# A state-space block on eight cores: one token tile of u*B as a product with a diagonal, laid out by DMAs, and a convolution's first step moved to GpSimd

## The chip, the cores and the metric

One Trainium2 chip, 8 cores, one program on all of them. The metric is the device time in microseconds of the slowest core. Engines are named as the profile names them: PE (TensorE), ACT (ScalarE), DVE (VectorE), POOL (GpSimd), SP (SyncE, which here only issues DMAs).

## The reference

The block adds a selective state-space layer and a linear layer with int4-quantised weights and a low-rank term to its input, all on the layer-normalised input.

```
xn = layernorm(x)                                    # x: 4 x 1024 x 256
xc = silu(conv1d(xn, conv_w, taps=4) + conv_b)       # per channel, causal
delta = softplus(xc @ Wd.T + bd)
B = xc @ Wb.T ; C = xc @ Wc.T                        # 16 states each
h[t] = exp(A * delta[t]) * h[t-1] + delta[t] * xc[t] * B[t]    # per channel and state
y[t] = sum over states of h[t] * C[t]
attn = (y * sigmoid(xn @ Wg.T + bg)) @ Wo.T + bo
q = clip(round(kernel / scale), -8, 7) * scale       # scale = max|kernel| / 7
ffn = xn @ q + bias + (xn @ a) @ b
out = x + attn + ffn
```

## The kernel before

Each sequence of 1024 tokens is shared by two cores, 512 tokens (T) each. A core has its own tokens (MAIN) and the 512 ahead of them (PREFIX); the prefix serves only to find the state at the start of the main part. Channels lie on the 128 partitions in two halves (h), tokens along the free axis; a token tile (tt) is 128 tokens, four per core. Everything is fp32. Each engine has one instruction list written out by hand, and semaphores tie the lists together.

**The head.** DVE and ACT normalise, PE transposes, and the convolution of the main part runs on DVE: main_first scales the own token, main_tap(h, k) adds the taps k = 0, 1, 2, in place in PSUM. ACT applies SiLU, PE projects delta, B and C. In between POOL makes the quantisation scales (scales()), WoT*0.5, the sum xb = x + bias, and u = delta*xc of the prefix; quantise() on DVE is three 128x512 steps behind POOL's scales and ACT's q_near.

**The state loop,** for n = 0 to 15:
- ACT: exponentials(n, h) make the decays of both parts, three states ahead; times_c(n-1) multiplies four token-major tiles of h by C; times_b_last(n+3) makes the token tiles of u*B that POOL leaves.
- POOL: times_b(n) makes the other token tiles of u*B (u_tok * bc_tok, a scalar per token, which lies on the partition there) and times_u_halves(n) multiplies the prefix decays by u.
- PE: turn_ub(n+1, h) transposes the four u*B tiles into a PSUM bank of the ring ub_ps, after the scan that used the bank; sum_states(n-2) adds h*C up; fill_b(n+2) spreads B over the partitions; in four states linear() adds the feed-forward product; turn_states(n) transposes the scanned states.
- DVE: start_state(n, h) sums the prefix into the first state h0, scan(n, h) runs the recurrence over 512 tokens.

A state so needs 28 transposes on PE, two start_state and two scans on DVE. The last state's products with C go through c_last and POOL's hc_last instead, then yg, project_out and the stores.

The tiles of u*B that ACT makes are set by one line:

```
return 2 if n == 1 else 0 if n % 4 == 1 else 1
```

## Time and profile before

| | |
|---|---|
| Runs | 105.0, 108.9, 110.44 us; median 108.9 |
| Profiled execution | 104.75 us, span of its slowest core 103.0 us |
| Spans of the eight cores | 101.9 to 103.0 us |
| Granted TensorE clock, core 0 | 0.966 of full speed over the span |
| Busy in the span | PE 90%, DVE 85%, ACT 80%, POOL 78% |

The page is of core 0, the slowest. Busy shares are means over the head (0 to some 42 us), the loop of states (to some 94 us) and the tail. The times of the trace count from the start of the span.

### The profile page before, as it was taken

To read this page: it belongs to the slowest core of one execution; us is meant where nothing else is said; L and a number is where in the kernel's file an instruction comes from. 1 tells how busy PE (TensorE), PEld (TensorE's weight loads), DVE (VectorE), ACT (ScalarE), POOL (GpSimd) and SP (SyncE) were. 2 spreads that over 40 slices of the span, in tenths; PEclk is the share of its full clock that TensorE was granted. 3 is DMA by queue.
4 is the path that set the end of the run, shared out by engine and by line. 5 is a ranking of instruction groups with operands and counts; after the bars stand their busy time and mean duration, and the time that the engine had idled before them with its cause. 6 is when DMAs were issued, how large, how long until landed. Compare 5 with 4: busy or idle time off the path is not lost.

```text
span 103.0 us, 2409 instructions; the slowest of 8 cores (101.9 to 103.0 us)
## 1 busy us (share of the span) xinstructions
PE 92.4 (90%) x588; PEld 71.4 (69%) x588; DVE 87.4 (85%) x162; ACT 82.2 (80%) x145; POOL 80.6 (78%) x111
## 2 busy tenths in 40 slices
PE   3999699989999999489889999999999998999690
PEld 1335453435998458369779999889999876889560
DVE  0257888999958968999999999999999989996771
ACT  0526868389997999999999999999999999967000
POOL 3033686882999999999999989999899999974600
PEclk9999999999855799999999999999999999999999
DMA  0989400000000000000000000000000000000005
GB/s 14 229 231 352 150 0 3 0 3 10 0 0 0 0 0 0 0 0 6 3 0 0 3 0 6 0 0 0 6 3 0 0 0 3 6 0 0 0 0 204
DMA packets 1948, 3.18 MB, mean 31 GB/s; under 512 B 256, under 2 KB 640, under 8 KB 1936
## 3 DMA queue, kind: packets, MB, share of 16 engines
q1 hardware_dynamic: 1488, 2.39, 7.7%
q10 hardware_dynamic: 448, 0.65, 2.1%
q8 instruction: 5, 0.08, 0.3%
q14 instruction: 7, 0.06, 0.2%
HBM read 2.51 MB, written 0.52 MB: 30 GB/s over the span
## 4 chain that ended last, share of the span: by engine, by line
PE 65%; DVE 11%; issue 9%; DMA 7%; ACT 2%; ACTq 2%; POOLq 1%; POOL 0%; DVEq 0%
PE banks L828 13%; PE banks L863 11%; PE banks L873 10%; PE banks L800 8%; DMA x_tok<-x 7%; PE banks L834 4%; PE banks L882 4%; PE banks L779 4%; PE banks L851 3%; DVE hist L664 2%; PE banks L787 2%; DVE acc L584 2%; PE banks L816 2%; PE banks L794 2%; ACTq L408 1%
## 5 line engine op out<-in xcount | busy, mean ns | idle before, releaser
L664 DVE TENSOR_TENSOR_SCAN hist<-exps,h,banks 128x512 f32<-128x512 f32 (+1 forms) x32 | 38.2, 1232 | 0.8 <-PE banks L828 0.5
L449 ACT ACTIVATE exps<-steps,a_col 128x1024 f32<-128x1024 f32 x32 | 35.7, 1197 | 0.0
L340 POOL TENSOR_TENSOR exps<-exps,u 128x1024 f32<-128x1024 f32 x13 | 30.8, 2371 | 1.3 <-ACT exps L449 1.2
L457 ACT ACTIVATE hc_tok<-banks,bc_tok 128x256 f32<-128x256 f32 x60 | 24.4, 530 | 1.4 <-PE banks L863 1.2
L648 DVE SCALAR_TENSOR_TENSOR exps<-exps,banks 128x512 f32<-128x512 f32 x32 | 20.5, 676 | 2.0 <-POOL exps L340 0.9
L346 POOL TENSOR_SCALAR ub_tok<-u_tok,bc_tok 128x256 f32<-128x256 f32 x47 | 21.8, 483 | 0.0
L828 PE MATMUL banks<-consts_sb,ub_tok 128*128 128x128 f32 x120 | 17.5, 276 | 2.9 <-issue 1.5
L828 PEld LDWEIGHTS banks<-consts_sb,ub_tok 128*128 128x128 f32 x120 | 13.0, 141 | 5.7 <-issue 5.5
L863 PE MATMUL banks<-consts_sb,hist 128*128 128x128 f32 x120 | 16.3, 274 | 0.3
L873 PE MATMUL banks<-consts_sb,hc_tok 128*128 128x128 f32 x120 | 15.2, 273 | 0.0
L863 PEld LDWEIGHTS banks<-consts_sb,hist 128*128 128x128 f32 x120 | 13.5, 141 | 1.7 <-issue 1.1
L873 PEld LDWEIGHTS banks<-consts_sb,hc_tok 128*128 128x128 f32 x120 | 13.5, 141 | 0.0
L800 PE MATMUL banks<-consts_sb,bp_tok 128*128 128x128 f32 x64 | 10.1, 283 | 0.9 <-DVE exps L648 0.9
L890 PE MATMUL banks<-warm 128*128 128x512 bf16 x28 | 9.1, 496 | 1.7 <-POOL warm L297 1.7
L800 PEld LDWEIGHTS banks<-consts_sb,bp_tok 128*128 128x128 f32 x64 | 7.8, 143 | 1.8 <-issue 1.8
L309 POOL TENSOR_TENSOR rstd<-var_eps,minus_half 128x2 f32<-128x2 f32 x4 | 2.8, 697 | 7.3 <-DVE neg_mean L572 7.3
L890 PEld LDWEIGHTS banks<-warm 128*128 128x128 bf16 x28 | 3.3, 121 | 6.6 <-issue 5.3
L779 PE MATMUL banks<-xc,WdT 128*128 128x512 f32 x16 | 7.3, 601 | 0.5 <-ACT xc L437 0.4
L335 POOL TENSOR_TENSOR exps<-exps,u 128x512 f32<-128x512 f32 x6 | 7.6, 1299 | 0.0
L467 ACT ACTIVATE ub_tok<-u_tok,bc_tok 128x256 f32<-128x256 f32 x13 | 7.1, 552 | 0.1
L563 DVE BATCH_NORM_STATS2 stats<-x_tok 128x6 f32<-128x256 f32 x8 | 3.0, 416 | 4.5 <-DMA x_tok<-x 4.5
L779 PEld LDWEIGHTS banks<-xc,WdT 128*128 128x128 f32 x16 | 2.9, 189 | 4.9 <-issue 4.8
(105 smaller groups left out, 122.0 us busy)
## 6 DMA issues: line engine op xcount, KB each, us to landing
x_tok<-x SPq DMA_DIRECT2D x2, 128.0 KB, 2.8
x_tok<-x ACTq DMA_DIRECT2D x2, 128.0 KB, 4.0
x_tok<-x SPq DMA_DIRECT2D x1, 256.0 KB, 5.8
kern_sb<-kern SPq DMA_DIRECT2D x1, 256.0 KB, 6.9
x_tok<-x ACTq DMA_DIRECT2D x1, 256.0 KB, 7.3
WdT<-wd_t SPq DMA_DIRECT2D x1, 256.0 KB, 7.3
WgT<-wg_t SPq DMA_DIRECT2D x1, 256.0 KB, 7.5
bias_sb<-bias SPq DMA_DIRECT2D x1, 256.0 KB, 7.7
```

Of the source, the lines that this page charges most:

```text
L340: nc.gpsimd.tensor_tensor(eu, eu, u[:, PREFIX], ALU.mult).then_inc(eu_ready, HALVES)
L346: ins = nc.gpsimd.tensor_scalar(ub_tok_slot(n)[:, tt], u_tok[:, tt], bc_tok[:, tt, n:n + 1], 0.0, ALU.mult, ALU.add)
L449: nc.scalar.activation(slot(n)[:, h], steps[:, h], ACT.Exp, scale=a_col[:, h, n:n + 1]).then_inc(exps_ready, 1)
L457: ins = nc.scalar.activation(hc_tok[:, n % HCS, tt], hT_ps[:, tt], ACT.Identity, scale=bc_tok[:, tt, STATE + n:STATE + n + 1])
L648: nc.vector.scalar_tensor_tensor(out=eu, in0=eu, scalar=1.0, in1=b_ps, op0=ALU.mult, op1=ALU.mult, accum_out=h0[:, n, h:h + 1]).then_inc(h ...
L664: nc.vector.tensor_tensor_scan(hist_slot(n)[:, h, tok], slot(n)[:, h, MAIN, tok], ub_ps(i)[:, tok], start, ALU.mult, ALU.add).then_inc(sca ...
L779: ins = nc.tensor.matmul(delta_ps(c, e), WdT[:, h, e * P:(e + 1) * P], xc[:, c, h], start=(h == 1), stop=(h == 0))
L800: ins = nc.tensor.transpose(to[:, tt * P:(tt + 1) * P], tok[:, tt, n:n + 1].broadcast_to([P, P]), ident[:])
L828: ins = nc.tensor.transpose(ub_ps(i)[:, tt * P:(tt + 1) * P], ub_tok_slot(n)[:, tt, h * P:(h + 1) * P], ident[:])
L863: ins = nc.tensor.transpose(hT_ps[:, tt, h * P:(h + 1) * P], hist_slot(n)[:, h, tt * P:(tt + 1) * P], ident[:])
L873: ins = nc.tensor.matmul(y_ps(j)[:, h, t * P:(t + 1) * P], hc_tok[:, n % HCS, 2 * j + t, h * P:(h + 1) * P], ident[:], is_transpose=True, ...
L890: nc.tensor.matmul(warm_ps, warm[:, 0:P], warm[:], start=True, stop=True)
```

## The change

Two parts.

In the states 5, 7, 9, 11, 13 and 15 (by_diag) the last token tile of u*B is no longer made by ACT or POOL. PE multiplies u_tok's tile by a 128x128 matrix with B on its diagonal (b_diag), which gives the transposed tile at once. SP lays these matrices out: a DRAM image of zeros gets the 128 values of B on its diagonal by a DMA of 128 single elements, and another DMA loads the image, 64 KB, into one of two slots of b_diag. A slot is loaded again when the state that used it has been turned. In these states ACT has no tile and POOL three; before, ACT had one tile in 7, 11 and 15 and none in 5, 9 and 13, where POOL had four.

In the head, the first step of half 0's main convolution goes from DVE to POOL (first_main), within scales() behind s_inv; DVE's second prefix tap stands ahead of the maximum, and ACT's second step of q_near ahead of SiLU of half 1.

```diff
+    DIAGS = 2
+    images = dram("images", [DIAGS, P, P], "Internal")
+        first_main = sb("first_main", [P, T])
+        b_diag = sb("b_diag", [P, DIAGS, P])
...
+        by_diag = range(5, STATE, 2)
         def tiles_of_act(n):
-            return 2 if n == 1 else 0 if n % 4 == 1 else 1
+            return 2 if n == 1 else 0 if n in by_diag else 1
+        def tiles_of_pool(n):
+            return TT - tiles_of_act(n) - (n in by_diag)
+        def diag_of(i):
+            return i % DIAGS, i // DIAGS + 1
+        def on_diagonal(i):
+            return bass.AP(images.tensor, i % DIAGS * P * P, [[P + 1, P], [1, 1]])
...
             sp.dma_start(WoT[:], wo_in).then_inc(wo_loaded, 16)
+            sp.wait_ge(diags_zero, 1)
+            sp.dma_start(images.rearrange("s p k -> p s k"), b_diag[:]).then_inc(images_zero, 16)
+            def lay_out(i):
+                slot, times = diag_of(i)
+                if times > 1:
+                    sp.wait_ge(diag_made[slot], 16 * (times - 1))
+                sp.dma_start(on_diagonal(i), bc_tok[:, TT - 1, by_diag[i]:by_diag[i] + 1],
+                             allow_slow_non_contiguous=True).then_inc(image_made[slot], 16)
+            sp.wait_ge(images_zero, 16)
+            sp.wait_ge(bc_ready, 1)
+            lay_out(0)
+            lay_out(1)
+            for i in range(len(by_diag)):
+                slot, times = diag_of(i)
+                if times > 1:
+                    sp.wait_ge(ub_turned, HALVES * by_diag[i - DIAGS])
+                sp.wait_ge(image_made[slot], 16 * times)
+                sp.dma_start(b_diag[:, slot], images[slot]).then_inc(diag_made[slot], 16)
+                if i + DIAGS < len(by_diag):
+                    lay_out(i + DIAGS)
...
+            nc.gpsimd.memset(b_diag[:], 0.0).then_inc(diags_zero, 1)
...
                 nc.gpsimd.tensor_tensor(s_inv, s0, minus_one[:], ALU.pow).then_inc(inverse_ready, 1)
+                pool.wait_ge(copied_act, 3)
+                nc.gpsimd.tensor_scalar(first_main[:], own_tokens(MAIN, 0), col(TAP + PAD, 0), 0.0, ALU.mult, ALU.add
+                                        ).then_inc(first_made, 1)
...
-                for tt in range(TT - tiles_of_act(n)):
+                for tt in range(tiles_of_pool(n)):
...
-                for tt in range(TT):
+                for tt in range(TT - (n in by_diag)):
                     ins = nc.tensor.transpose(ub_ps(i)[:, tt * P:(tt + 1) * P],
                                               ub_tok_slot(n)[:, tt, h * P:(h + 1) * P], ident[:])
+                if n in by_diag:
+                    slot, times = diag_of(by_diag.index(n))
+                    pe.wait_ge(diag_made[slot], 16 * times)
+                    pe.wait_ge(u_tok_ready, PAIRS)
+                    ins = nc.tensor.matmul(ub_ps(i)[:, (TT - 1) * P:T], u_tok[:, TT - 1, h * P:(h + 1) * P],
+                                           b_diag[:, slot], start=True, stop=True)
```

On PE, around the turn of state 5. Before (L863 is turn_states, L828 turn_ub, L873 sum_states, L800 fill_b):

```order
34 L863 MATMUL banks<-consts_sb,hist 128x128 x8
35 L828 MATMUL banks<-consts_sb,ub_tok 128x128 x8
36 L873 MATMUL banks<-consts_sb,hc_tok 128x128 x8
37 L800 MATMUL banks<-consts_sb,bp_tok 128x128 x4
38 L851 MATMUL banks<-Wff,xn 128x256 x2
```

And in the changed kernel (L927 is turn_states, L886 and L892 turn_ub, L937 sum_states):

```order
34 L927 MATMUL banks<-consts_sb,hist 128x128 x8
35 L886 MATMUL banks<-consts_sb,ub_tok 128x128 x3
36 L892 MATMUL banks<-b_diag,u_tok 128x128
37 L886 MATMUL banks<-consts_sb,ub_tok 128x128 x3
38 L892 MATMUL banks<-b_diag,u_tok 128x128
39 L937 MATMUL banks<-consts_sb,hc_tok 128x128 x8
```

One transpose of each half has become a product with the diagonal; the order around it is the same. The same stands in the other five states.

On DVE, in the convolution of the head. Before:

```order
22 L695 TENSOR_REDUCE mx<-banks 128x1
23 L584 SCALAR_TENSOR_TENSOR acc<-banks,consts_sb,acc 128x510
24 L584 SCALAR_TENSOR_TENSOR acc<-banks,consts_sb,acc 128x511
25 L596 TENSOR_SCALAR banks<-banks,consts_sb 128x512
26 L603 SCALAR_TENSOR_TENSOR banks<-xn,consts_sb,banks 128x512
27 L596 TENSOR_SCALAR banks<-banks,consts_sb 128x512
28 L603 SCALAR_TENSOR_TENSOR banks<-xn,consts_sb,banks 128x512 x5
```

And changed:

```order
22 L637 SCALAR_TENSOR_TENSOR acc<-banks,consts_sb,acc 128x510
23 L755 TENSOR_REDUCE mx<-banks 128x1
24 L637 SCALAR_TENSOR_TENSOR acc<-banks,consts_sb,acc 128x511
25 L649 TENSOR_SCALAR banks<-banks,consts_sb 128x512
26 L661 SCALAR_TENSOR_TENSOR banks<-xn,consts_sb,banks 128x512 x2
27 L661 SCALAR_TENSOR_TENSOR banks<-xn,consts_sb,first_main 128x512
28 L661 SCALAR_TENSOR_TENSOR banks<-xn,consts_sb,banks 128x512 x3
```

One of the two scales (L596) is gone, the tap of half 0 reads first_main, and the second prefix tap stands ahead of the maximum.

On ACT, around the exponentials of state 11. Before, and then changed:

```order
52 L541 COPY linear_sb<-banks 128x512
53 L457 ACTIVATE hc_tok<-banks,bc_tok 128x256 x4
54 L449 ACTIVATE exps<-steps,a_col 128x1024 x2
55 L467 ACTIVATE ub_tok<-u_tok,bc_tok 128x256
56 L457 ACTIVATE hc_tok<-banks,bc_tok 128x256 x4
57 L449 ACTIVATE exps<-steps,a_col 128x1024 x2
```

```order
50 L594 COPY linear_sb<-banks 128x512
51 L510 ACTIVATE hc_tok<-banks,bc_tok 128x256 x4
52 L502 ACTIVATE exps<-steps,a_col 128x1024 x2
53 L510 ACTIVATE hc_tok<-banks,bc_tok 128x256 x4
54 L502 ACTIVATE exps<-steps,a_col 128x1024 x2
```

The tile of u*B (L467) behind the exponentials of state 11 is gone, as in 7 and 15; the exponentials of state 12 follow one instruction earlier.

## Rows read from the trace of the kernel before

**Rows 1.** Spans and mean granted TensorE clock of the cores, core 6.
```profile
core 6: 102.5 us, clock 1.000
```

**Rows 2.** Windows of core 0: length, busy us of each engine, PEclk, DMA.
```profile
25.70:38.70 13.00, 13.00 (x60) 9.91 (x59) 10.50 (x18) 12.26 (x17) 12.65 (x14) 0.74 0.00 0
42.40:94.40 52.00, 48.54 (x401) 44.41 (x402) 50.82 (x87) 50.53 (x92) 48.82 (x55) 1.00 0.01 2
```

**Rows 3.** Timeline of DVE in the loop: start, length, instruction, idle time before.
```profile
61.86 2.45 DVE L664 TENSOR_TENSOR_SCAN hist<-exps,h,banks 128x512 f32<-128x512 f32 x2 [0.28 <-PE banks L828]
64.23 0.66 DVE L648 SCALAR_TENSOR_TENSOR exps<-exps,banks 128x512 f32<-128x512 f32 x1
...
67.79 0.66 DVE L648 SCALAR_TENSOR_TENSOR exps<-exps,banks 128x512 f32<-128x512 f32 x1
...
75.21 0.69 DVE L648 SCALAR_TENSOR_TENSOR exps<-exps,banks 128x512 f32<-128x512 f32 x1 [0.21 <-POOL exps L340]
...
79.14 0.69 DVE L648 SCALAR_TENSOR_TENSOR exps<-exps,banks 128x512 f32<-128x512 f32 x1 [0.17 <-POOL exps L340]
...
83.30 0.69 DVE L648 SCALAR_TENSOR_TENSOR exps<-exps,banks 128x512 f32<-128x512 f32 x1 [0.49 <-POOL exps L340]
...
90.58 0.67 DVE L648 SCALAR_TENSOR_TENSOR exps<-exps,banks 128x512 f32<-128x512 f32 x1
```

**Rows 4.** Timeline of POOL around state 12.
```profile
76.67 2.36 POOL L340 TENSOR_TENSOR exps<-exps,u 128x1024 f32<-128x1024 f32 x1 [0.19 <-ACT exps L449]
79.01 1.85 POOL L346 TENSOR_SCALAR ub_tok<-u_tok,bc_tok 128x256 f32<-128x256 f32 x4
```

**Rows 5.** Timeline of ACT, one iteration of its loop.
```profile
72.80 1.65 ACT L457 ACTIVATE hc_tok<-banks,bc_tok 128x256 f32<-128x256 f32 x4
74.22 2.30 ACT L449 ACTIVATE exps<-steps,a_col 128x1024 f32<-128x1024 f32 x2
76.30 0.61 ACT L467 ACTIVATE ub_tok<-u_tok,bc_tok 128x256 f32<-128x256 f32 x1
76.70 1.68 ACT L457 ACTIVATE hc_tok<-banks,bc_tok 128x256 f32<-128x256 f32 x4
```

**Rows 6.** Chain that ended last: start, length, what.
```profile
25.21 1.71 PE banks L794 x16
...
62.19 0.87 PE banks L873 x8
...
96.62 3.71 PE banks L882 x16
```

**Rows 7.** Timelines of the head: ACT, then PE, DVE and POOL.
```profile
15.67 1.07 ACT L427 COPY xn<-banks 128x512 f32<-128x512 f32 x2 [1.21 <-PE banks L760]
...
20.71 0.69 ACT L437 ACTIVATE xc<-banks,consts_sb 128x512 f32<-128x512 f32 x1 [1.82 <-DVE banks L603]
...
21.54 3.67 PE L779 MATMUL banks<-xc,WdT 128*128 128x512 f32 x8 [0.36 <-ACT xc L437]
...
22.11 1.34 DVE L615 SCALAR_TENSOR_TENSOR q_res<-q_near,sc,kern_sb 128x512 f32<-128x512 f32 x1
23.55 0.75 DVE L618 SCALAR_TENSOR_TENSOR q_res<-q_near,sc,q_res 128x512 f32<-128x512 f32 x1
...
30.63 1.29 DVE L642 TENSOR_TENSOR banks<-u,banks 128x512 f32<-128x512 f32 x2 [0.85 <-PE banks L800]
...
15.45 0.19 POOL L320 CAST scale_hi<-sc 128x1 bf16<-128x1 f32 x1
...
18.76 0.62 POOL L362 TENSOR_SCALAR WoT<-WoT 128x512 f32<-128x512 f32 x1
...
20.54 2.35 POOL L366 TENSOR_TENSOR xb<-x_tok,bias_sb 128x1024 f32<-128x1024 f32 x1 [0.47 <-POOL bias_sb L364]
25.14 2.50 POOL L370 TENSOR_TENSOR u<-delta_p,xc 128x512 f32<-128x512 f32 x2 [2.25 <-ACT delta_p L442]
```

**Rows 8.** DMA issues: count, KB each, median us to landing.
```profile
out<-xn_tok SPq DMA_DIRECT2D x2, 128.0 KB, 2.0
```

More of the change, by code:

```diff
@@ L176, in build_program @@
         conv_link = sem("conv_link")
+        first_made = sem("first_made")
         conv_done = sem("conv_done")
@@ L197, in build_program @@
         ub_act = sem("ub_act")
+        diags_zero = sem("diags_zero")
+        images_zero = sem("images_zero")
+        image_made = [sem(f"image_made{i}") for i in range(DIAGS)]
+        diag_made = [sem(f"diag_made{i}") for i in range(DIAGS)]
         ub_turned = sem("ub_turned")
@@ L495, in _ @@
                                  ).then_inc(q_near_ready, 1)
-            silu(MAIN, 1)
             act.wait_ge(q_near_ready, 1)
             nc.scalar.activation(q_near[:], q_near[:], ACT.Identity, bias=rounder[:, 1:2]).then_inc(q_near_ready, 1)
+            silu(MAIN, 1)
             silu(MAIN, 0)
@@ L590, in prefix_tap, with main_first @@
                     ins.then_inc(conv_done_dve, 1)
-            def main_first(h):
-                sums = xT_ps(MAIN, h)
-                dve.wait_ge(copied_act, 3 - h)
-                link(nc.vector.tensor_scalar(sums, sums, col(TAP + PAD, h), None, ALU.mult))
+            def main_first():
+                sums = xT_ps(MAIN, 1)
+                dve.wait_ge(copied_act, 2)
+                link(nc.vector.tensor_scalar(sums, sums, col(TAP + PAD, 1), None, ALU.mult))
                 return steps_of_conv[0]
             def main_tap(h, k, last):
-                dve.wait_ge(conv_link, last)
                 sums = xT_ps(MAIN, h)
+                if (h, k) == (0, 0):
+                    dve.wait_ge(first_made, 1)
+                    dve.wait_ge(copied_act, 3)
+                else:
+                    dve.wait_ge(conv_link, last)
                 ins = nc.vector.scalar_tensor_tensor(out=sums, in0=conv_tokens(MAIN, h, k), scalar=col(TAP + k, h),
-                                                     in1=sums, op0=ALU.mult, op1=ALU.add)
+                                                     in1=first_main[:] if (h, k) == (0, 0) else sums,
+                                                     op0=ALU.mult, op1=ALU.add)
                 if k < PAD - 1:
@@ L693, in _ @@
             prefix_tap(0)
+            prefix_tap(1)
             dve.wait_ge(max_rows, 1)
             nc.vector.tensor_reduce(mx[:, 1:2], max_ps, AX.X, ALU.max).then_inc(max_all, 1)
-            prefix_tap(1)
             prefix_tap(2)
-            at1 = main_first(1)
+            at1 = main_first()
             dve.wait_ge(pads_ready, 1)
             at1 = main_tap(1, 0, at1)
-            at0 = main_first(0)
             at1 = main_tap(1, 1, at1)
-            at0 = main_tap(0, 0, at0)
+            at0 = main_tap(0, 0, None)
             main_tap(1, 2, at1)
```

## The prediction

> **What bounds the kernel now.** I started at the spans and clocks. Core 0, the slowest, has 103.0 us; core 6 has 102.5 at a full clock [rows 1], so the lower clock of core 0 costs little. The windows [rows 2] show the state loop, 52 us with PE busy 48.5, DVE 50.8, ACT 50.5 and POOL 48.8: no engine has more than 3.5 us to give, and a busy share does not tell which one sets the pace. The order of DVE's work does [rows 3]. Its undisturbed state takes 3.56 us, from start_state at 64.23 to that at 67.79. Seven states on from 64.23, state 8, would be 24.9 us, and state 15 starts at 90.58, after 26.35. So 1.43 us of waits are left there, all for POOL's times_u: start_state comes 0.30, 0.37 and 0.60 later than 3.56 would bring it in states 11, 12 and 13, and 0.16 in the two after. One more wait is for PE, before the scan of state 7, 0.28. POOL [rows 4] takes 2.34 for times_u and 0.46 for each tile of times_b (1.85 for four): 3.73 with three tiles, 4.19 with four. ACT [rows 5] takes 1.42 for four times_c, 2.08 for two exponentials and 0.40 for one tile of u*B: 3.90 with a tile, 3.50 without. Both average more than DVE's 3.56, have used up their lead by state 11, and POOL in turn waits for ACT's exponentials (0.19 us in state 12).
>
> PE's rate comes from the chain of work that ended last [rows 6]: 8 transposes in 0.87 us, 0.109 each; the 16 records of the eight 32-column fp32 products in 1.71, 0.107 each; the 16 of the eight 256-column ones in 3.71, 0.232 each. A true fp32 product shows as two records, a transpose as one. A state is 28 transposes, 3.05 us.
>
> The head is bound by DVE's convolution and then by PE. ACT waits 1.82 us for the third tap of half 1, PE 0.36 for the SiLU behind it, and from there PE runs with hardly a gap into the loop, with DVE waiting for it (0.85 at 30.63) [rows 7].
>
> **The change, part by part.**
>
> *Work taken off ACT and POOL.* ACT loses one tile in states 7, 11 and 15, 3 x 0.40 = 1.20 us. POOL loses one in states 5, 9 and 13, 3 x 0.46 = 1.39 us. Both come to 3.7 per state from 5 on, still above DVE's 3.56, so waits shrink but do not all go. I followed the three engines forward. POOL's tile of state 5 goes into POOL's own lateness from the head (below). ACT's tile of state 7 gives nothing: behind it stands times_c(4), which needs PE's turn_states(4), late by a linear(). ACT's tile of state 11 brings the exponentials of 12 to 14 forward by 0.3 to 0.4. POOL's tile of 9 is cut short by ACT's exponentials, that of 13 counts whole. Counted without the head, start_state of 11 comes at 75.28 (75.21 before), of 12 at 78.97 (79.14), of 13 at 82.72 (83.30), of 15 at 89.99 (90.58). So 0.59 us is gained, PE's price in states 5 and 7 already in it. The tile of 15 lies behind all exponentials and is worth nothing.
>
> *Diagonal products.* In six states two transposes become two fp32 products of 128 columns, 12 in all. No row has that shape. From below: two records at 0.107, the 32-column rows, 0.214. From above: the whole 256-column product, 0.464. I take 2 x 0.109 = 0.218, as a record of twice the columns takes 0.232, so half of them should be bound by the same 0.109 as a transpose. Surplus 0.109 each (bounds 0.105 and 0.355), 1.31 us of PE in total. Most of it lies in PE's own waits for scans, 0.2 to 0.5 per state without linear(). On the path is one in state 5 (half 1) and one in state 7 (half 0), where two linear() of 0.87 us have put PE behind: 0.22, and that scan of state 7 waits for it. In state 11 PE is behind too, but the scan there has 0.4 us left. The last one, state 15 half 1, stands ahead of turn_states(14), times_c(14), c_last and POOL's hc_last: 0.11 on the path to the end.
>
> *The images.* Six writes of 128 single elements and six loads of 64 KB, all on SP's queue, where nothing is queued behind but the stores of the output, due after 100 us. The first needs bc_tok, which stands ahead of first_times_b (30.63), and is due at the turn of state 5, three states before state 8 at 64.23, near 52. A later load waits for the turn of the state four before, so it has nearly four states, some 14 us, and its image is written ahead of that. The stores of 128 KB here landed in 2.0 us [rows 8]. Bounds for a leg are nothing and, with 128 separate pieces, some multiple of 2.0; I take 2 to 4 and cost it at nothing. The cover is 14 us; what exceeds it would stop PE in odd states. The Trainium skill, "DMA: Bandwidth & Descriptors", Specifications, says that pieces below 512 B make the DMA engine read, modify and write; no row of this case has a 4-byte piece, and by that rule a leg is slower but still one round trip, so the sum stays. The 128 KB of zeros stands behind WoT in the queue, after the loads that the head waits for.
>
> *The head.* DVE loses one 128x512 scale to POOL and one tap moves ahead of the maximum. main_first still waits for ACT's copy, which is the first of two begun at 15.67 (1.07 both), so it starts at 16.3, not earlier. From there, at the 0.66 of independent and the 0.86 of dependent steps that L603's rows have, the taps come at 17.2, 18.0, 18.7 (half 0), 19.4, 20.0 and 20.9. The third tap of half 1 ends at 20.1, 0.5 us earlier than now (SiLU at 20.71), its SiLU at 20.9, and PE, free at 21.18, goes straight on: 0.36 us, the whole of PE's wait, is gained and no more, since PE is then the late one. first_main on POOL starts at 16.85 and takes 0.62 to 1.25 (WoT's and u's prices for 128x512), done by 18.1 at the latest and so before its tap at 18.7. q_near's second step now stands ahead of SiLU on ACT and ends at about 19.6: free.
>
> *What that does to POOL.* The chain of scales, at 15.45 now, begins after first_main at 17.5 to 18.1 and moves by up to 2.6 us; so does what follows it up to xb. POOL's wait of 2.25 us before u swallows it: xb ends at 24.9 to 25.5 instead of 22.89, u begins 0 to 0.4 late. DVE's quantise begins at 21.7 and will now meet xb with its third step, not its first. The row of the first step shows the price: 1.34 us while xb ran, 0.75 for the second when xb was done [rows 7]. The third is then held to xb's end, DVE reaches its own scans near 26.0, 0.9 later than now, and first_times_b at about 30.5, where it met PE at 30.63 before: 0.85 us of wait are the cover, used up but not exceeded. If it is exceeded by 0.4 the head's gain is gone.
> The Trainium skill, "SBUF — State Buffer", Who interferes with whom, has a rule against this move: a DVE instruction with two SBUF inputs and a GpSimd instruction that reads SBUF exclude each other for a whole instruction. By it the third step is held for all that is left of xb, which agrees with the 1.34; by a plain slowdown it would end some 0.6 earlier. Under the rule the cover at first_times_b is used up, under the other 0.6 of it would be left, and the first rival below would deserve 0.05 less.
>
> **The sum.** Against the profiled execution's own 104.75 us (span 103.0 and 1.75 around it): head -0.36, loop -0.59, last diagonal +0.11, together -0.84, so 103.9, 0.8% less. The three runs are 105.0, 108.9 and 110.44: their median lies 4.15 above the profiled execution, with no row to explain it. Moved by the same 0.8% the median is 108.0. A change within 2% is about what a measurement of this kernel can't tell from none.
>
> **The rivals.**
> *Head's gain lost or diagonals dearer on PE.* One of the thin covers fails (DVE at first_times_b, or PE at states 7 and 11), and what ACT and POOL give back is eaten. For it: in a state with a linear() PE has 3.05 + 0.87, more than DVE's 3.56. Own time 104.3 to 105.1. Chance 0.17.
> *All waits of DVE go.* If the exponentials came far enough ahead, 1.43 + 0.28 in the loop, 0.36 in the head and a lag or two behind them would be saved, 2.1 to 2.2: 102.6, 2.1% less. Against it: 3.7 on ACT and POOL is more than 3.56. Chance 0.10.
> *PE becomes the bound, slower than before.* If a diagonal product costs the upper bound (surplus 0.355), an odd state takes PE 3.05 + 0.71 = 3.76 and its two restarts after waits, over DVE's 3.56. It decides from a surplus of about 0.2 each. Price: four odd states near a linear() at 0.71 and two at 0.4 is 3.6, less the 0.95 gained: 107.4, 2.6% slower. A diagonal that lands late stops the same place. Chance 0.08.
> *The clock, not the change.* core 0 had 0.74 in the stretch from 25.7 to 38.7 [rows 2], a mixture of the levels 1.2 and 2.4 GHz, at a cost of about 0.5 us against core 6. If its dip changes, 0.5 either way, inside the range.
>
> **How the numbers follow.** Forecast 0.65, the rivals 0.17, 0.10 and 0.08. By own time that is 102.9 to 105.3, or 107.0 to 109.5 where the middle run is like the one shown. The middle run may also be like the fastest, 105.0 before, and then reads about 104; so the range is 103.5 to 109.8. Faster by over 2%: 0.12, slower by over 2%: 0.08, within: 0.80.
>
> **What would show it.** PE's wait for SiLU before the second block of delta products is gone; first_main ends before 18; the third quantise step takes over 1.3 us; DVE's delays for times_u from state 11 on fall from 1.4 to about 0.8 us in sum; diagonal records stand 0.109 apart; PE never waits for a diagonal image. A wait of PE ahead of line 892, or records further than 0.2 us apart, would make the forecast wrong.

## The result, and the profile of the changed kernel

The changed kernel takes 110.0 us (median; 108.6 to 114.0), the kernel before 107.0 beside it on the same chip (105.0 to 110.4). The ratio is 1.038, interval 1.020 to 1.055: slower. A second build of the same text gave 1.028 [1.022, 1.034]. Some executions, of whatever kernel, are some per cent longer and show a lower clock on some cores; ratios and spans leave these out. The forecast was 108.0, no change.

The table cuts the execution at six events: DVE's first instruction on the last tile of x, PE's first delta product, DVE's first_times_b (the first u*B), the end of DVE's last scan, the end of DVE's last sum for the output, and the end of the span. Means over the eight cores of one profiled execution each, in us:

| | last x tile | to first delta product | to first u*B on DVE | to end of last scan | to last sum | to end | span |
|---|---|---|---|---|---|---|---|
| before | 10.70 | 7.10 | 12.28 | 63.50 | 6.40 | 2.40 | 102.4 |
| changed | 11.21 | 7.14 | 13.75 | 63.65 | 6.52 | 3.03 | 105.3 |

The first column scatters (10.67 to 11.21 over the kernels below, whatever was changed), so 0.5 of the 2.9 us is not counted as the change's. The 2.4 us of the others are 1.47 in the head, 0.15 in the loop, 0.12 in the tail and 0.63 at the output stores. The core shown is core 4, the slowest, where x also landed late.

```profile
core 4: 106.9 us, clock 0.968
```

The head of core 4, ACT, then PE, DVE and POOL (start, length, instruction, idle time before):

```profile
23.42 0.69 ACT L490 ACTIVATE xc<-banks,consts_sb 128x512 f32<-128x512 f32 x1 [0.83 <-DVE banks L661]
...
19.16 7.25 PE L837 MATMUL banks<-xc,WdT 128*128 128x512 f32 x16
...
30.69 0.62 PE L858 MATMUL banks<-consts_sb,bc_tok 128*128 128x128 f32 x4 [0.81 <-DVE bc_tok L769]
31.75 0.64 PE L874 MATMUL banks<-consts_sb,u 128*128 128x128 f32 x4 [0.44 <-DVE u L691]
33.08 1.09 PE L858 MATMUL banks<-consts_sb,bp_tok 128*128 128x128 f32 x4 [0.69 <-DVE bp_tok L774]
...
34.81 5.72 PE L898 MATMUL banks<-xn,WgT 128*128 128x512 f32 x8
...
24.33 1.03 DVE L677 SCALAR_TENSOR_TENSOR q_res<-q_near,sc,q_res 128x512 f32<-128x512 f32 x1
25.47 2.66 DVE L680 SCALAR_TENSOR_TENSOR q_val<-q_res,sc,q_near 128x512 f32<-128x512 f32 x1
28.05 2.31 DVE L685 TENSOR_TENSOR_SCAN steps<-delta_p,banks 128x511 f32<-128x511 f32 x2
...
30.47 2.16 DVE L691 TENSOR_TENSOR u<-steps,xc 128x512 f32<-128x512 f32 x2
...
32.92 1.29 DVE L701 TENSOR_TENSOR banks<-u,banks 128x512 f32<-128x512 f32 x2
...
18.56 0.70 POOL L371 TENSOR_SCALAR first_main<-xn,consts_sb 128x512 f32<-128x512 f32 x1 [0.72 <-ACT xn L480]
...
24.96 2.62 POOL L419 TENSOR_TENSOR xb<-x_tok,bias_sb 128x1024 f32<-128x1024 f32 x1
27.54 2.94 POOL L423 TENSOR_TENSOR u<-delta_p,xc 128x512 f32<-128x512 f32 x2
```

Against [rows 7]: PE's 16 delta products are one block, its 0.36 us for SiLU is gone. But DVE's third quantise step (L680) begins 0.51 us behind POOL's xb, takes 2.66 us and ends at 28.13, 0.55 behind xb's end, and the scans begin at once behind it. main_u (L691) then runs beside POOL's u. What was 0.85 us of DVE waiting for PE on core 0 is now PE waiting for DVE, 0.81 + 0.44 + 0.69.

That 0.85 us was core 0's alone, where the clock was low. Cores 1 and 2 had 0.62 and 0.52, and on the other five DVE went into first_times_b with no wait for PE. Core 3 of the kernel before, where a wait would stand in brackets:

```profile
29.55 1.29 DVE L642 TENSOR_TENSOR banks<-u,banks 128x512 f32<-128x512 f32 x2
```

So in the changed kernel DVE's lateness comes through in full on these five: 13.75 us to the first u*B where they had 12.02. Of the 1.73, 1.28 are the later start of DVE's scans and 0.46 the longer main_u.

Behind PE's waits the eight gate products take 5.72 us (3.60 to 5.72 by core, mean 4.68; before 3.60 to 4.57, mean 3.88). The window of the gate products on core 4, with the columns of [rows 2]:

```profile
34.80:40.60 5.80, 5.80 (x13) 2.45 (x12) 4.76 (x7) 5.34 (x8) 5.80 (x9) 0.63 0.07 11
```

PE is busy all the time there with a granted clock of 0.63, mostly the 1.2 GHz level. The mean over the span does not show it.

The loop: PE at the turn of state 5, half 1; DVE's scan of state 7 and its start of states 10, 11 and 15; then POOL's times_u of state 11, as in [rows 4]:

```profile
57.04 0.52 PE L886 MATMUL banks<-consts_sb,ub_tok 128*128 128x128 f32 x3 [0.27 <-issue]
57.40 0.39 PE L892 MATMUL banks<-b_diag,u_tok 128*128 128x128 f32 x2
57.62 0.60 PE L937 MATMUL banks<-consts_sb,hc_tok 128*128 128x128 f32 x4
...
65.41 2.45 DVE L723 TENSOR_TENSOR_SCAN hist<-exps,h,banks 128x512 f32<-128x512 f32 x2 [0.39 <-PE banks L892]
...
74.90 0.66 DVE L707 SCALAR_TENSOR_TENSOR exps<-exps,banks 128x512 f32<-128x512 f32 x1
...
78.92 0.69 DVE L707 SCALAR_TENSOR_TENSOR exps<-exps,banks 128x512 f32<-128x512 f32 x1 [0.24 <-POOL exps L393]
...
93.68 0.66 DVE L707 SCALAR_TENSOR_TENSOR exps<-exps,banks 128x512 f32<-128x512 f32 x1
...
76.44 2.37 POOL L393 TENSOR_TENSOR exps<-exps,u 128x1024 f32<-128x1024 f32 x1 [0.51 <-ACT exps L502]
```

A diagonal product is two records: from the first of them at 57.40 to the next instruction at 57.62 there are 0.22 us. On the two cores whose gate products took 3.60 us, first u*B to last scan is 62.81 us, against 63.0 to 63.6, mean 63.4, on five such cores before: the loop did gain 0.6. DVE starts state 10 at 74.90 and state 15 at 93.68: 18.78 us for five states, 0.98 more than 3.56 each; before it was 1.43 more.

The images, and the output stores (issues: count, KB, median us to landing; then SP's timeline, where one row is the issue of all three stores):

```profile
b_diag<-images SPq DMA_DIRECT2D x6, 64.0 KB, 1.9
...
images<-bc_tok SPq DMA_DIRECT2D x6, 0.5 KB, 1.4
out<-xn_tok SPq DMA_DIRECT2D x2, 128.0 KB, 2.3
...
102.95 2.18 SPq L331 DMA_DIRECT2D out<-xn_tok  x3
```

Before, the same three issues took 1.50 us on every core.

### The profile page after: what moved, and what is told of

Its sections match the earlier page's. It is cut to its first block, busy times and chain, and to the rows that moved or that the text cites. A ratio compares the mean times of both kernels' runs of the same rounds, so it can differ in the third digit from the quotient of the medians.

```text
span 106.9 us, 2480 instructions; the slowest of 8 cores (104.1 to 106.9 us)
## 1 busy us (share of the span) xinstructions
PE 92.4 (86%) x600; PEld 71.5 (67%) x600; DVE 89.8 (84%) x161; ACT 81.7 (76%) x142; POOL 81.8 (76%) x110
## 4 chain that ended last, share of the span: by engine, by line
PE 57%; DVE 12%; issue 11%; DMA 8%; ACT 4%; ACTq 2%; POOLq 1%; DVEq 0%; POOL 0%
PE banks L886 11%; PE banks L927 11%; PE banks L937 10%; DMA x_tok<-x 8%; PE banks L858 7%; PE banks L898 5%; PE banks L946 3%; PE banks L915 3%; PE banks L892 3%; DVE banks L661 2%; DVE hist L723 2%; ACTq L461 1%; ACT L553 1%; PE banks L907 1%; DVE u L691 1%
## 5 line engine op out<-in xcount | busy, mean ns | idle before, releaser
L399 POOL TENSOR_SCALAR ub_tok<-u_tok,bc_tok 128x256 f32<-128x256 f32 x44 | 20.4, 483 | 0.0
L886 PE MATMUL banks<-consts_sb,ub_tok 128*128 128x128 f32 x108 | 16.3, 276 | 2.6 <-issue 1.3
L927 PE MATMUL banks<-consts_sb,hist 128*128 128x128 f32 x120 | 15.9, 273 | 0.1
L937 PE MATMUL banks<-consts_sb,hc_tok 128*128 128x128 f32 x120 | 15.2, 273 | 0.0
L886 PEld LDWEIGHTS banks<-consts_sb,ub_tok 128*128 128x128 f32 x108 | 11.8, 141 | 5.0 <-issue 4.9
L927 PEld LDWEIGHTS banks<-consts_sb,hist 128*128 128x128 f32 x120 | 13.7, 141 | 0.8 <-issue 0.4
L937 PEld LDWEIGHTS banks<-consts_sb,hc_tok 128*128 128x128 f32 x120 | 13.5, 141 | 0.0
L954 PE MATMUL banks<-warm 128*128 128x512 bf16 x28 | 7.9, 445 | 1.7 <-POOL warm L345 1.7
L388 POOL TENSOR_TENSOR exps<-exps,u 128x512 f32<-128x512 f32 x6 | 8.1, 1374 | 0.0
L898 PE MATMUL banks<-xn,WgT 128*128 128x512 f32 x8 | 5.7, 880 | 0.0
```

The lines of the kernel that those rows point to most:

```text
L399: ins = nc.gpsimd.tensor_scalar(ub_tok_slot(n)[:, tt], u_tok[:, tt], bc_tok[:, tt, n:n + 1], 0.0, ALU.mult, ALU.add)
L886: ins = nc.tensor.transpose(ub_ps(i)[:, tt * P:(tt + 1) * P], ub_tok_slot(n)[:, tt, h * P:(h + 1) * P], ident[:])
L898: ins = nc.tensor.matmul(gate_ps(e), WgT[:, h, e * P:(e + 1) * P], own_tokens(MAIN, h), start=(h == 0), stop=(h == HALVES - 1))
L927: ins = nc.tensor.transpose(hT_ps[:, tt, h * P:(h + 1) * P], hist_slot(n)[:, h, tt * P:(tt + 1) * P], ident[:])
L937: ins = nc.tensor.matmul(y_ps(j)[:, h, t * P:(t + 1) * P], hc_tok[:, n % HCS, 2 * j + t, h * P:(h + 1) * P], ident[:], is_transpose=True, ...
L954: nc.tensor.matmul(warm_ps, warm[:, 0:P], warm[:], start=True, stop=True)
```

## The experiments

"Span" is the mean over cores and over all compared runs of a kernel. Before has 102.3 to 102.5 in every set, and its time in these sets is 104.7 to 105.3 us. Most of these ratios differ from 1 by less than 2%, so each is read with its interval and its stages.

| kernel | ratio, interval | span |
|---|---|---|
| changed, first and second build | 1.038 [1.020, 1.055]; 1.028 [1.022, 1.034] | 105.3; 105.0 |
| e1 diagonals alone | 1.006 [1.001, 1.011] | 102.7 |
| e2 head alone | 1.018 [1.008, 1.027] | 104.3 |
| e3 changed, xb in the loop | 1.011 [1.003, 1.020] | 103.9 |
| e4 changed, zeros stored later | 1.022 [1.014, 1.029] | 104.7 |
| e13 changed, PE kept busy in the head | 1.019 [1.015, 1.023] | 104.0 |
| e5 diagonals alone, output stores by ACT | 0.997 [0.992, 1.002] | 102.6 |
| e6 changed, POOL's pieces in the tail, stores by ACT | 1.000 [0.997, 1.004] | 102.9 |
| e7 as e6, without diagonals | 1.001 [0.995, 1.006] | 102.6 |
| e8 before, POOL's pieces in the tail | 0.999 [0.995, 1.003] | 102.5 |
| e14 as e6, PE kept busy in the head | 0.993 [0.989, 0.997] | 101.3 |
| e16 diagonals, fewer waits of PE | 0.991 [0.987, 0.995] | 101.4 |
| e17 before, more waits of PE | 1.018 [1.014, 1.023] | 103.1 |
| e18 as e14, fewer waits of PE | 0.997 [0.994, 1.001] | 101.3 |

**The two parts apart.** e1_diag_only is before with the diagonals and SP's lay-outs, e2_head_only is before with the diff's moves in the head.

> Diagonals alone, with the head of the kernel before. Theory A (the loss comes from the head: POOL's scales chain moves late, xb meets quantise, DVE and then PE are late, PE's clock falls in the gaps): the head is as before (first delta product to first u*b about 12.0 us), the loop from there to the last output is 0.4 to 0.7 us shorter than before, ratio 0.99 to 1.00. Theory B (the images' DMAs slow the loads of x, or the diagonals slow PE): the last x tile lands 0.5 us or more later than before, or the loop is longer; ratio 1.01 to 1.03.

> The head's moves alone, all u*B tiles as before. Theory A: the third quantise step takes about 2.6 us, first delta product to first u*b 13.7 us instead of 12.0, the gate products take up to 5.7 us on some cores; ratio 1.02 to 1.04. Theory B: ratio 0.995 to 1.00.

Measured in span: +0.35 us for the diagonals, +1.96 for the head, together 2.3 of the 2.6 to 2.9. In e2 the stage to the first u*B is 13.75 us, exactly as in the changed kernel, in e1 12.15. DVE of e2, core 4:

```profile
24.09 2.65 DVE L633 SCALAR_TENSOR_TENSOR q_val<-q_res,sc,q_near 128x512 f32<-128x512 f32 x1
26.67 2.31 DVE L638 TENSOR_TENSOR_SCAN steps<-delta_p,banks 128x511 f32<-128x511 f32 x2
```

So the head is lost by its own moves. In e1 the loop takes 62.5 us on the four cores that stayed at full clock in head and loop, against 63.6 on the three such cores before, a gain of 1.0. Yet e1 isn't faster, and misses the 0.99 to 1.00 of Theory A: its stage from the last sum to the end is 3.23 us, 0.8 more than before.

**Is it xb that holds the quantise step?** e3 takes POOL's xb out of the head and makes it a tile at a time behind times_b of the states 4, 5, 8 and 11; e4 holds the store of zeros back until WoT and x have landed, to see if it delays x.

```diff
-            nc.gpsimd.tensor_tensor(xb[:], x_tok[:, MAIN], bias[:, 0].unsqueeze(1).broadcast_to([P, TT, D]), ...)
+                if n in XB_STATES:
+                    nc.gpsimd.tensor_tensor(xb[:, tt], x_tok[:, MAIN, tt], bias[:, 0], ALU.add)
```
```diff
+            sp.wait_ge(wo_loaded, 16)
+            sp.wait_ge(x_loaded[MAIN][1], 16)
```

> The changed kernel with POOL's sum xb = x + bias, 2.35 us in one piece in the head, cut into four token tiles in states 4, 5, 8 and 11 of the loop, where POOL waits for ACT. Theory A: the third quantise step is back at 0.75 us, DVE's step scans start 1.5 to 2 us earlier relative to the first delta product, first delta product to first u*b at or under 12.0 us, ratio 0.985 to 1.00. Theory B: nothing moves by more than the 0.6 us of each tile, ratio 1.03.

> The changed kernel, with the store of the zero images held back until all loads of x and of WoT have landed. Theory A: the head from the first delta product on is the same (13.7 us to first u*b), the last x tile lands as in the changed kernel within the scatter of cores, ratio 1.03 to 1.04. Theory B (the store competes with the loads): the last x tile is used at 10.7 us in the mean of the cores as before, not 11.2, and the ratio falls to 1.02 or less.

In e3 the third step is 0.75 us again and main_u 1.70 (DVE of core 4):

```profile
24.81 0.75 DVE L682 SCALAR_TENSOR_TENSOR q_val<-q_res,sc,q_near 128x512 f32<-128x512 f32 x1
25.64 2.33 DVE L687 TENSOR_TENSOR_SCAN steps<-delta_p,banks 128x511 f32<-128x511 f32 x2
...
28.07 1.70 DVE L693 TENSOR_TENSOR u<-steps,xc 128x512 f32<-128x512 f32 x2
```

The stage to the first u*B falls to 11.57 us on six cores: 2.2 below the changed kernel and 0.45 below the 12.02 that five of before's cores have. That is not the 0.36 of the forecast, which was to come from PE: DVE's own scans begin 0.45 earlier here, and it doesn't wait for PE on these cores. The four tiles cost it again: first u*B to last scan is 64.7 on the six cores, and the ratio of 1.011 misses Theory A's 0.985 to 1.00. POOL has nothing to give in the loop. e4 left the stage at 13.75 and the x loads in their scatter (10.91): the store of zeros is not a cause.

**What PE's waits cost through the clock.** e13_warm_again is the changed kernel with eight bf16 products of 512 columns, their result unused, in PE's three waits:

```diff
+            keep_warm(3, banks[:, 5])
...
+            keep_warm(2, banks[:, 5])
...
+            keep_warm(3, banks[:, 0])
```

> The changed kernel with warm-up products in PE's three waits of the head, against the run before it. If the clock's fall there costs the slowest cores time: gate products 3.6 us on all cores, ratio lower than the changed kernel's by 0.005 to 0.015. If it does not matter: the same ratio within 0.004.

The gate products take 3.60 us on all eight cores; PE of core 4:

```profile
28.87 0.81 PE L954 MATMUL banks<-warm 128*128 128x512 bf16 x3
29.82 0.93 PE L858 MATMUL banks<-consts_sb,bc_tok 128*128 128x128 f32 x4
30.54 1.06 PE L954 MATMUL banks<-warm 128*128 128x512 bf16 x2
...
32.25 1.39 PE L954 MATMUL banks<-warm 128*128 128x512 bf16 x3
...
34.35 3.60 PE L898 MATMUL banks<-xn,WgT 128*128 128x512 f32 x8
```

1.028 falls to 1.019 and the span by 1.1 us. A first profile of the same kernel, e11_warm_in_gaps, also has 3.60 us on all eight cores; it has no ratio.

That is not the whole price of the clock. On seven of e13's cores the clock still fell for a time ahead of the gate products, as it did on all sixteen cores of the two builds of the changed kernel; core 6 of e13 and cores 0, 6 and 7 of e11 stayed at 2.4 GHz through head and loop. Windows of core 3 of the changed kernel, the best there, and of core 6 of e13:

```profile
27.00:41.00 14.00, 12.59 (x66) 8.79 (x66) 13.52 (x21) 12.87 (x18) 13.85 (x14) 0.88 0.07 10
```
```profile
27.00:41.00 14.00, 13.28 (x76) 8.60 (x76) 13.65 (x22) 13.47 (x19) 13.84 (x15) 1.00 0.06 10
```

From the first delta product to the end of the last scan, in us:

| kernel | mean of eight cores | cores that stayed at 2.4 GHz |
|---|---|---|
| before | 75.8 | 75.6 (three) |
| e1 | 75.1 | 74.6 (four) |
| changed | 77.4 | none |
| e13, e11 | 76.6 (e13) | 75.3 (one and three) |

So the lower clock costs the changed kernel about 2.1 us there, and before 0.2. At full clock the stretch is 0.3 us shorter than before's and only 0.8 longer than e1's, although DVE comes to the first u*B 1.73 us later: ACT and POOL get ahead of it meanwhile, and the loop of these four cores takes 61.6 us, 2.0 less than before. This takes it that the unused products change nothing but the clock; their stage to the first u*B is 13.75 as well.

**POOL's pieces where POOL is idle.** e6 moves WoT*0.5 and half of xb behind POOL's last times_u, ahead of hc_last, with the stores on ACT's queue; e7 is e6 without diagonals and with the stores on SP, e8 is before with these pieces moved alone; e14 is e6 with three of the bf16 products.

```diff
-            nc.gpsimd.tensor_scalar(WoT[:], WoT[:], 0.5, 0.0, ALU.mult, ALU.add)
-            nc.gpsimd.tensor_tensor(xb[:], x_tok[:, MAIN], ...)
+            nc.gpsimd.tensor_tensor(xb[:, 2:TT], x_tok[:, MAIN, 2:TT], ...)
...
+            nc.gpsimd.tensor_tensor(xb[:, 0:2], x_tok[:, MAIN, 0:2], ...)
+            nc.gpsimd.tensor_scalar(WoT[:], WoT[:], 0.5, 0.0, ALU.mult, ALU.add)
```

> The whole change, with POOL's WoT*0.5 and two of the four tiles of xb moved from the head to the idle time of POOL ahead of its last products, and the output stores on ACT's queue. Theory A: third quantise step 0.75 to 1.4 us instead of 2.66, first delta product to first u*b 11.6 to 12.2 us instead of 13.75, loop as in the changed kernel; together about 3 us less than the changed kernel, ratio 0.98 to 0.99. If A is wrong: 13 us or more there, ratio over 1.00.

> The head's moves alone with the same two POOL pieces moved to the tail; no diagonals. Theory A: the first delta product to first u*b 11.6 to 12.2 us; loop as before, since POOL sets its pace: where the head is early, the loop waits; ratio 0.99 to 1.00. Rival: the head's moves are bad by themselves (first_main late, tap waits), 12.5 us or more, ratio 1.01 or more.

> The kernel before, with only the two POOL pieces moved to the tail. Control for the two runs above: what moving them gives without the head's moves and without diagonals. Theory A: quantise's first step 0.75 to 1.0 us instead of 1.34, first delta product to first u*b unchanged at 12.0 us since PE bounds it there, ratio 0.995 to 1.005.

> The whole change with POOL's WoT*0.5 and two tiles of xb moved to the tail, the stores on ACT's queue, and three warm-up products among the narrow products of the head (one behind the 32-column ones, one behind the 16-column ones, one behind the first turn of u). Theories A and E together: first delta product to first u*b 11.6 us on most cores instead of 12.0 to 12.5, gate products 3.6 us on all, ratio 0.985 to 0.995. If the warm-up products only lengthen PE's work: 12.2 us or more, ratio 1.00 or more.

The third step is 0.75 us in e6, e7 and e8, the stage to the first u*B 12.2 to 12.4: the loss is gone, but no gain over before is left, where 0.98 to 0.99 was expected of e6. Its head and loop are 0.7 us shorter than before's, and its stores, at 3.16 us from the last sum to the end, take that back. DVE and POOL of e6, core 4:

```profile
23.28 1.58 DVE L679 SCALAR_TENSOR_TENSOR q_res<-q_near,sc,q_res 128x512 f32<-128x512 f32 x1
...
28.05 2.15 DVE L693 TENSOR_TENSOR u<-steps,xc 128x512 f32<-128x512 f32 x2
...
22.77 1.54 POOL L411 TENSOR_TENSOR xb<-x_tok,bias_sb 128x512 f32<-128x512 f32 x1
25.18 2.89 POOL L415 TENSOR_TENSOR u<-delta_p,xc 128x512 f32<-128x512 f32 x2 [0.87 <-ACT delta_p L491]
```

The half of xb still holds one step, which again ends 0.55 us behind xb's end, and on three of the eight cores POOL's u holds main_u as well. e14 is 0.7% faster than before. Four of its cores stayed at full clock; there the stage to the first u*B is 12.05 us and not the 11.6 of the forecast, so its gain isn't in the head. It is the loop's, as in e6, and here the stores are in time and leave it (2.41 us from the last sum to the end).

**Why the stores are late.** All the kernels with diagonals above but e14 had them late, so their own queue, the single elements and the image traffic were tried in turn: e5 stores the output from ACT's queue, e9 writes no single elements (one tile of u*B is zero there), e10 loads only the first two images (later states use an old B), e15 moves no images at all (that tile is zero again).

> Diagonals alone as in the first run of this study, but the three output stores are issued from ACT's queue instead of SP's. Theory C (SP's queue, with 1536 small pieces more in it, issues slower: three stores took 2.2 to 2.6 us of issue against 1.5): issue of the three back to 1.5 us, end of the last sum to end of the span 2.2 us instead of 3.2, ratio 0.99 to 1.00. Rival D (the memory or the engines of the DMA are slower, whichever queue issues): still 3 us or more behind the last sum, ratio 1.005 as with the stores on SP.

> Diagonals alone, but the six writes of 128 single elements are left out, so the images stay zero and one token tile of u*B is zero in six states; the loads of the images remain. Asked: why the three output stores of a kernel with diagonals take 2.2 to 2.6 us to issue and end 3.2 us behind the last sum, against 1.5 and 2.4. If the single-element writes are the reason, both numbers fall back to 1.5 and 2.2 to 2.5 on all cores; if not, they stay at 2.2 or more and 3.0 or more. The head and the loop are those of diagonals alone (12.0 and 62.5 to 63.3 us).

> Diagonals alone, with all six single-element writes but only the first two image loads; the later odd states use the old diagonals, so their last token tile has the wrong B. If the number of pieces of 512 B from the image loads is the reason for the slow stores, issue falls to 1.5 us and the end to 2.2 to 2.5 us behind the last sum; if it is the single-element writes, they stay at 2.2 or more and 3.0 or more. PE never waits for a diagonal in either.

> Diagonals alone without any image DMA: no store of zeros, no single-element writes, no loads; b_diag stays zero, so one token tile of u*B is zero in six states. If the image traffic as a whole makes the output stores late, they are back at 1.5 us of issue and 2.2 to 2.5 us behind the last sum; if they stay at 2.2 and 3.0 us, the reason lies in PE's or the loop's timing, not in DMAs.

None of the four brings the stores back: last sum to end 3.06, 3.02, 3.03 and 2.99 us, issue 2.0 to 2.6. So it isn't DMA work of the change. The DMA rows around the stores show another thing. The first block is before, core 0 (99.5 to 103.5), the second e15, core 0 (99.13 to 103.13), both from 0.25 us ahead of the first store's issue, in 40 slices of 0.1 us, and the queues (packets, MB, share of the 16 engines' time):

```profile
GB/s 0 0 0 0 0 0 0 0 0 0 20 348 389 348 328 389 492 297 287 348 338 277 144 297 358 369 195 21 0 0 0 0 0 0 0 0 0 0 0 0
...
q1 hardware_dynamic: 432, 0.52, 36.7%
```
```profile
GB/s 0 0 0 0 0 0 164 0 0 0 20 328 369 328 369 348 430 226 62 21 0 20 20 20 20 82 297 348 338 236 123 297 389 358 175 21 0 0 0 0
...
q1 hardware_dynamic: 432, 0.52, 37.1%
q8 instruction: 1, 0.02, 1.7%
```

In e15 a fetch of instructions (the single 164 in the seventh slice, queue 8) lies some 0.4 us behind the issue of the first store. The first store's data follow as before, then some 0.6 us are nearly empty ahead of the second. In before there is no fetch and no hole. It was the same on all eight cores of the changed kernel, e1, e5, e6 and e15 (fetch 0.2 to 1 us behind the first issue; 2.0 to 2.6 us for the issue of the three). In e14, where the stores were in time, the fetch lay 0.1 to 0.6 us ahead of them (1.6 to 1.8 us).

One kernel shows both. In e13 the fetch comes 0.3 to 0.5 us behind the first issue on seven cores, which take 2.0 to 3.0 us for the three; on core 5 it comes 0.56 us ahead, and they take 1.55. SP of e13, core 7, then core 5:

```profile
100.00 2.04 SPq L331 DMA_DIRECT2D out<-xn_tok  x3
```
```profile
99.37 1.55 SPq L331 DMA_DIRECT2D out<-xn_tok  x3
```

Core 1 of e11 agrees (0.6 ahead, 1.50 us). Core 5 of e11 seems to speak against it, with the fetch 0.7 ahead and 2.15 us, but its clock was 0.88, its three results came 1.05 us apart and not 0.7, and its last sum to end is 2.17 us: the stores waited for their data and were not late. Queue 8 follows PE's list, as e17 shows, which alters nothing but that.

e16 is e1 with fewer wait instructions on PE, for values that are waited for already; e17 is before with 48 more; e18 is e14 treated as e16.

```diff
-                pe.wait_ge(ub_pool, n)
-                pe.wait_ge(ub_act, acts_up_to(n))
+                if h == 0:
+                    pe.wait_ge(ub_pool, n)
+                    pe.wait_ge(ub_act, acts_up_to(n))
...
-                    pe.wait_ge(diag_made[slot], 16 * times)
-                    pe.wait_ge(u_tok_ready, PAIRS)
+                    if h == 0:
+                        pe.wait_ge(diag_made[slot], 16 * times)
+                    if n == by_diag[0] and h == 0:
+                        pe.wait_ge(u_tok_ready, PAIRS)
```
```diff
+                for _ in range(4 if n in range(5, STATE, 2) else 0):
+                    pe.wait_ge(ub_pool, n)
```

> The diagonals alone, with fewer wait instructions in TensorE's list: turn_ub waits for ub_pool and ub_act ahead of its first half only, for the diagonal ahead of the first half only, and for u_tok once. In every profile with diagonals so far an instruction fetch of 0.02 MB (queue 8 of the page) falls 0.2 to 0.8 us behind the first output store and the issue of the three stores takes 2.0 to 2.6 us; in the profiles of kernels without diagonals no such fetch falls there and it takes 1.5. Theory D: the longer list of TensorE crosses a fetch just there and the stores pay for it. It expects here no fetch at the stores, their issue 1.5 us, from the last sum to the end 2.4 us instead of 3.2, spans near 102.0, ratio to before 0.995 to 1.001. Rival E: something else of the diagonals (the second operand, the extra tile of SBUF, TensorE's order) delays the stores. It expects the issue at 2.0 to 2.6 again and a ratio of 1.003 to 1.008.

> The kernel before with 48 wait instructions more in TensorE's list, four ahead of each turn_ub of the states 5, 7 to 15, all for a value already reached; no diagonals, and the same work otherwise. Theory D (a fetch of TensorE's list beside the stores) expects a sixth fetch on queue 8 near the stores, if the list is now long enough, and then an issue of 2.0 to 2.6 us where the fetch falls within 0.8 us behind the first store, 1.5 where it falls ahead; ratio 1.003 to 1.01 in the first case. Rival E expects no change of the stores: 1.5 us and 2.4 us from the last sum to the end, ratio 1.000 within 0.005.

> The kernel with all moves, POOL's pieces in its tail and three products that keep TensorE busy in the head, with the same fewer waits of TensorE. The version with all waits measured 0.9932 against before. Theory D expects the fetch gone from the end and the stores as there (1.5 to 1.6 us of issue), so 0.990 to 0.994; Rival E expects 0.993 or, if fewer waits shift nothing, the same as before it within 0.002.

In e16 and e18 the fetch is gone from the last 10 us of all eight cores, the issue is 1.50 to 1.64 us and last sum to end 2.31 and 2.37. SP and the DMA row of e16, core 0 (97.52 to 101.52):

```profile
97.77 1.50 SPq L331 DMA_DIRECT2D out<-xn_tok  x3
```
```profile
GB/s 0 0 0 0 0 0 0 0 0 0 102 328 348 369 369 451 389 307 287 358 328 236 133 317 348 348 215 10 0 0 0 0 0 0 0 0 0 0 0 0
```

e16 is 0.9% faster than before, its span 1.3 us below e1's. By stages of the profiles 0.9 of that are the stores, 0.2 the loop (62.72 after 62.94) and 0.2 the tail (6.31 after 6.52). The part of the loop is the clock's scatter: on cores at full clock the loop takes 62.5 to 62.6 us in both. The part of the tail goes with waits dropped in state 15. There PE of core 0, first e1, then e16:

```profile
90.20 0.52 PE L877 MATMUL banks<-consts_sb,ub_tok 128*128 128x128 f32 x3 [0.29 <-issue]
```
```profile
88.74 0.39 PE L885 MATMUL banks<-b_diag,u_tok 128*128 128x128 f32 x2
89.12 0.52 PE L877 MATMUL banks<-consts_sb,ub_tok 128*128 128x128 f32 x3
```

e17 did not do what Theory D named as its first case. Its list is long enough for a sixth fetch of queue 8 on seven of the eight cores, but that comes only behind the stores (the window 103.0 to 105.0 of core 0, whose span is 102.4), so they keep their 1.50 us:

```profile
q8 instruction: 1, 0.02, 3.4%
q14 instruction: 1, 0.01, 1.2%
```

The kernel is 1.8% slower all the same: the tail takes 6.86 us (+0.46), and what lies outside the slowest core's span 2.55 us, where before has 1.78. The first goes with the eight waits more in state 15. The second goes with the fetch past the end: this time is 1.5 to 1.6 us in e1, e3, e5, e9, e10, e15 and e16, whose profiles show no fetch there, 1.7 to 1.8 in before, the changed kernel and e2, e6, e7, e8 and e18, which show one on queue 14, and 2.55 in e17 with one on each queue. That the fetch causes it was not tested apart. By the same measure 0.2 of the 1.0 us by which e16 beats before lie outside its span.

e18 missed: Theory D expected 0.990 to 0.994, it has 0.997. The fetch is gone and its mean span is e16's, but its slowest core is 0.5 us longer and 0.2 more lie outside; why its slowest core is longer stays open.

## Why the prediction was wrong

**The step that failed is the head's, at the cover of DVE at first_times_b.** The prediction saw the mechanism: xb moves behind first_main, meets the third quantise step and holds it. It priced the scans 0.9 us later, found 0.85 of cover and called that used up but not exceeded.

The cover was not there. The 0.85 us was read on core 0, where PE was slowed by its clock (0.74 in [rows 2]); on five of the eight cores DVE didn't wait for PE at all. And DVE came later than priced. The scans begin 1.28 us later, because xb begins 2.76 us later, past the 2.6 that were the bound, and takes 2.62 us for 2.35. main_u takes 2.16 us where e3 has 1.70, because POOL's u had moved beside it, which the forecast left out: another 0.46. Together that is the 1.73 of the five cores. First delta product to first u*B came out at +1.47 us in the mean, instead of -0.36; e2 shows 13.75 with the head alone, e3 11.57 with xb away.

The sum was also not consistent in itself. It books the whole 0.36 us of PE's wait, yet its own first_times_b at 30.5 is 0.13 ahead of the old 30.63, so by its own numbers no more than 0.13 was to be had.

The rule that the prediction quoted, the Trainium skill, "SBUF — State Buffer", Who interferes with whom, is borne out, and the plain slowdown beside it is not. On every core of before, the changed kernel, e2, e6 and e14 the quantise step that meets xb ends 0.55 us behind xb's end, whether it began 1.57 us behind xb's start (before) or 0.51 (the others). The prediction followed the rule, and then let the cover end it.

**A second link had no term.** When PE becomes the waiting engine, its clock falls: 0.63 of full speed over the gate products, 5.72 us instead of 3.60 on core 4. Keeping PE busy (e13) brings back 1.1 us of span, and cores that stayed at full clock put the whole price at about 2.1 us from the first delta product to the last scan. That is more than the head's lateness costs by itself, about 0.8 behind e1. The prediction took the clock for a mixture that might shift by 0.5 either way, apart from the change, where it hangs on the change.

**A third had none either: the end of the kernel.** The longer list of PE puts an instruction fetch just behind the first output store, 0.6 to 0.8 us. It is not among the costs, the rivals or the bounds. e16 shows the cost gone with the fetch, and e13 shows both cases in one kernel.

**What held.** PE's wait for SiLU is gone. The images are never waited for: their legs take 1.4 and 1.9 us where 2 to 4 was taken. A diagonal product costs 0.22 us, 0.11 more than a transpose. DVE's wait for PE before the scan of state 7 went from 0.28 to 0.39 us. The loop was forecast to gain 0.59, counted without the head; e1, which has the old head, gained 1.0 on cores at full clock, so this term was too small. DVE's delays from state 11 on fell from 1.43 to 0.98, where 0.8 was named. The tail's +0.11 was 0.12, which is in part luck: e16, with the same product and fewer waits on PE, has 6.31 us, less than before's 6.40, so PE's wait instructions count as much in it as the records do. first_main ended before 18 on three cores only (17.50 to 17.89); on core 4 it was 19.26, as x was late there by 1.65 us.

The rival "head's gain lost" named the right place, but stopped at 105.1 because it let the waits only eat what was won. The rival on the slower side was put on PE's diagonals, where the risk was not.

## What to carry to other kernels

A GpSimd operation that is moved later on a full engine must be checked against every DVE step that it now meets, each priced to the end of the other, and against who waits for DVE then. A wait that is to cover a delay must be read on all cores: on a core with a lower clock it is longer than on the rest. A wait that passes to TensorE costs its clock as well, and that can be the larger part. A change that adds instructions to a list, waits included, can move a fetch of that list beside a DMA at the end: look for the instruction queues in the last microseconds, and drop waits that an earlier one already covers.

## What the runs showed of the hardware

- A DVE step with two SBUF inputs, 0.75 us alone, that meets a GpSimd add ends 0.55 us behind the add's end: 2.66 us when it begins 0.51 behind the start of a 2.62 us add, 1.58 when it begins 0.51 behind the start of one of 1.54, 1.31 to 1.35 when it begins 1.57 behind the start of one of 2.35 (every core of before, the changed kernel, e2, e6 and e14).
- After waits of 0.81, 0.44 and 0.69 us between short products, PE runs 512-column fp32 products at a granted clock of 0.63; eight take up to 5.72 us instead of 3.60. Unused bf16 products in the waits brought 3.60 on all cores of e13 and e11, but kept the clock up throughout on four of these sixteen only.
- 128 single elements of 4 bytes from SBUF to DRAM land in 1.4 us, a load of 64 KB in 1.9.
- An instruction fetch of 0.02 MB within 1 us behind the first of three stores goes with 0.5 to 1.1 us more for the issue of the three (1.5 on one core of e13); 0.1 to 0.6 us ahead of it, with 0 to 0.3. That the fetch is the cause rests on its place in the profiles, on e13 and e14, and on e16, which took both away; what in the queues makes the hole stays open.
- In e1 PE stands idle for 0.29 us between the two halves of state 15's turn_ub, with five wait instructions in its list around the first diagonal product; in e16, where two are left there, the gap is gone.
